# Attention with exact splits: VectorE reads PSUM or one SBUF operand, GpSimd makes every low part of the probabilities

### Which function is being tuned?

```python
h = layernorm(x, g1, be1) * (1.0 + scale_msa) + shift_msa
q, k, v = moveaxis((h @ Wqkv + bqkv).reshape(B, L, 3, H, HD), 2, 0)
attn = softmax(einsum('blhd,bmhd->bhlm', q, k) * HD ** (-0.5))
out = einsum('bhlm,bmhd->blhd', attn, v).reshape(B, L, D)
x = x + gate_msa * (out @ Wproj + bproj)
```

### What was edited?

The float32 copies `r32` and `gated` are gone. ScalarE writes only the high part from PSUM (for the normalised rows it also writes the float32 value back into the same PSUM bank). VectorE makes the low part from PSUM and the high part. A bank of PSUM is therefore free only when VectorE has read it, no longer when ScalarE has.

VectorE no longer makes low parts of probabilities: all eight pairs of a head are GpSimd's. The multiplication of the context by the inverse sums (`normalise`) moves from VectorE to GpSimd; the two halves stand in front of the pairs 1 and 5 of the next head. The two operations behind the last maximum of a head become one reduction with a negated result on VectorE and a scaling on ScalarE. The sum of the two parts of the context becomes a reduction over one operand.

```diff
@@ TensorE @@
                 if part == 0:
-                    before = order[n - 2] if n >= 2 else None
+                    before = order[n - NBANK] if n >= NBANK else None
                     if before and before[0] == "p":
-                        pe.wait_ge(gated_done, b * 8 + before[1] + 1)
+                        pe.wait_ge(x1_ready, b * 8 + before[1] + 1)
                     elif before:
-                        pe.wait_ge(bg_hi, b * NSP + sp_at[before] + 3)
+                        pe.wait_ge(bg_lo, b * NSP + sp_at[before] + 1 + NBANK)
...
-                if r in DVE_PAIRS:
-                    pe.wait_ge(lo_dve, b * (NDV * H) + NDV * h + DVE_PAIRS.index(r) + 1)
-                else:
-                    pe.wait_ge(lo_pool, b * (NPL * H) + NPL * h + POOL_PAIRS.index(r) + 1)
+                pe.wait_ge(lo_pool, b * (8 * H) + 8 * h + r + 1)
@@ ScalarE @@
-            def for_split(n, done, src, places, **func):
-
-                nc.scalar.activation(r32[n % R32][:], src, ACT.Identity, **func)
+            def high(done, places, **func):
+
                 for piece, place in places:
                     ins = nc.scalar.activation(place, piece, ACT.Identity, **func)
                 ins.then_inc(done, 1)
 
+            def high_of_norm(done, src, hi, func):
+
+                nc.scalar.activation(hi, src, ACT.Identity, **func)
+                nc.scalar.activation(src, src, ACT.Identity, **func).then_inc(done, 1)
...
+            def scale_maxima(b, h):
+                act.wait_ge(both_done, b * H + h + 1)
+                nc.scalar.activation(neg_max[:, h % 2, :], row_max[:, h % 2, :], ACT.Copy,
+                                     scale=1.0 / M_UNIT).then_inc(max_done, 1)
@@ GpSimd @@
+            def normalise(b, h, half):
+
+                n = 2 * h + half
+                pool.wait_ge(inv_done, b * (2 * H) + n + 1)
+                pool.wait_ge(sum_done, b * (2 * H) + n + 1)
+                if n == 0:
+                    pool.wait_ge(bg_full, b * NBG + bg_at["o", NT - 1, KC - 1] + 1)
+                nc.gpsimd.tensor_tensor(o_rows[:, TG * half:TG * (half + 1), h * HD:(h + 1) * HD], o_sum[half][:],
+                                        inv_l[half][:].unsqueeze(2).to_broadcast([P, TG, HD]),
+                                        ALU.mult).then_inc(o_ready, 1)
+
...
-                    for r in POOL_PAIRS:
+                    for r in range(8):
...
+                        if r == 1 and h:
+                            normalise(b, h - 1, 0)
+                        if r == 5 and h:
+                            normalise(b, h - 1, 1)
@@ VectorE @@
-            def low_of(n, done, places):
-
-                for piece, hi, lo in places(r32[n % R32][:]):
-                    ins = nc.vector.tensor_tensor(lo, piece, hi, ALU.subtract)
+            def low_of(task, src, done):
+
+                kind = task[0]
+                if kind in ("o", "x"):
+                    u, fc = task[1:]
+                    ins = nc.vector.tensor_tensor(h_lo[u][:, fc, :], src, h_hi[u][:, fc, :], ALU.subtract)
+                elif kind == "qk":
+                    c, u = task[1:]
+                    tok = slice(u * TILE, (u + 1) * TILE)
+                    ins = nc.vector.scalar_tensor_tensor(
+                        out=qk_lo[:, c, tok], in0=src, scalar=t["cols"][:, C_QK + c:C_QK + c + 1],
+                        in1=qk_hi[:, c, tok], op0=ALU.add, op1=ALU.subtract)
+                else:
+                    for (heads, hi), (_, lo) in zip(v_places(*task[1:], False), v_places(*task[1:], True)):
+                        ins = nc.vector.tensor_tensor(lo, by_heads(src)[:, :, heads], hi, ALU.subtract)
                 ins.then_inc(done, 1)
...
-                nc.vector.tensor_tensor(gated[n % 2][:], product, gate[:, 0, :], ALU.mult).then_inc(free, 1)
-                dve.wait_ge(free, free_value)
+                nc.vector.tensor_tensor(product, product, gate[:, 0, :], ALU.mult).then_inc(gated_done, 1)
+                dve.wait_ge(gated_done, b * 8 + n + 1)
                 dve.wait_ge(x_biased, b * 8 + n + 1)
-                nc.vector.tensor_tensor(xr[n % 4][:], gated[n % 2][:], xr[n % 4][:], ALU.add).then_inc(x1_ready, 1)
+                nc.vector.tensor_tensor(xr[n % 4][:], product, xr[n % 4][:], ALU.add).then_inc(x1_ready, 1)
...
-                    nc.vector.tensor_tensor(row_max[:, e, :], half_max[:, e, :, 0], half_max[:, e, :, 1],
-                                            ALU.max).then_inc(both_done, 1)
-                    dve.wait_ge(both_done, b * H + h + 1)
-                    nc.vector.tensor_scalar(neg_max[:, e, :], row_max[:, e, :], -1.0 / M_UNIT, None,
-                                            ALU.mult).then_inc(max_done, 1)
-
-            def low_part(b, h, r):
-                dve.wait_ge(exp_done, b * (16 * H) + 16 * h + 2 * r + 4)
-                flat = p32[r % RING][:].rearrange("p c n -> p (c n)")
-                nc.vector.tensor_tensor(p_lo[r % RING][:].rearrange("p c n -> p (c n)"), flat,
-                                        flat.bitcast(BF16)[:, 1::2], ALU.subtract).then_inc(lo_dve, 1)
-
-            def normalise(b, h, half):
+                    nc.vector.tensor_reduce(row_max[:, e, :], half_max[:, e, :, :], AX_X, ALU.max,
+                                            negate=True).then_inc(both_done, 1)
+
+            def row_sums(b, h, half):
...
-                nc.vector.tensor_tensor(o_sum[half][:], raw[half][:, :, HD:2 * HD], raw[half][:, :, 0:HD],
-                                        ALU.add).then_inc(sum_done, 1)
...
+                parts = raw[half][:, :, 0:2 * HD].rearrange("p g (k d) -> p g d k", k=2)
+                nc.vector.tensor_reduce(o_sum[half][:], parts, AX_X, ALU.add).then_inc(sum_done, 1)
...
-                        if r == 0 and h:
-                            low_part(b, h - 1, 7)
-                        if r == 4:
-                            low_part(b, h, 3)
+                        if r == 3 and h:
+                            row_sums(b, h - 1, 1)
                         if r == 7:
-                            if h:
-                                normalise(b, h - 1, 1)
-                            normalise(b, h, 0)
+                            row_sums(b, h, 0)
```

More of the change, by code:

```diff
@@ L72 @@
 RING = 4
-R32 = 2
 LAG = 3
-DVE_PAIRS = (3, 7)
 SM_HALVES = 2 * GPB
@@ L79 @@
 ROW_AT = 7
-POOL_PAIRS = tuple(r for r in range(8) if r not in DVE_PAIRS)
 def prologue(nc, ctx, t, dram):
@@ L265, in attention @@
     h_lo = [sb(f"h_lo{u}", [P, KC, TILE], BF16) for u in range(NT)]
-    r32 = [sb(f"r32_{i}", [P, TILE], F32) for i in range(R32)]
     qk_hi = sb("qk_hi", [P, 2 * KC, L], F16)
@@ L282, in attention @@
     gate = sb("gate_att", [P, 2, D], F32)
-    gated = [sb(f"gated{i}", [P, D], F32) for i in range(2)]
     waited = sb("waited", [P, 1], F32)
@@ L289, in attention @@
     pv = ctx.enter_context(nc.psum_tensor("pv", [P, TG, P], F32))
-    bg = [ctx.enter_context(nc.psum_tensor(f"bg{i}", [P, TILE], F32)) for i in range(2)]
+    NBANK = 2
+    bg = [ctx.enter_context(nc.psum_tensor(f"bg{i}", [P, TILE], F32)) for i in range(NBANK)]
     def work(i):
@@ L433, in window @@
             def window(b, last):
-                wait(bg_lo, b * NSP + R32)
+                wait(bg_lo, b * NSP + NBANK)
                 load_gate(b)
@@ L448, in window @@
                         if h + NST - 1 == H:
-                            wait(bg_lo, b * NSP + sp_at["qk", KC, 1] + 1 + R32)
+                            wait(bg_lo, b * NSP + sp_at["qk", KC, 1] + 1 + NBANK)
                         load_stacks(h + NST - 1)
@@ L540, in dense_piece @@
                     if task[1] % TG == 0 and part == 0:
-                        pe.wait_ge(bg_lo, b * NSP + sp_at["o", task[1] // TG, 3] + 1 + R32)
+                        pe.wait_ge(bg_lo, b * NSP + sp_at["o", task[1] // TG, 3] + 1 + NBANK)
                     mm = rows_product(out[:], task[1], U_PROJ, slice(0, D), range(2 * part, 2 * part + 2))
@@ L544, in dense_piece @@
                     if part == 0 and task[1] == 0:
-                        pe.wait_ge(bg_lo, b * NSP + sp_at["x", task[2], 3] + 1 + R32)
+                        pe.wait_ge(bg_lo, b * NSP + sp_at["x", task[2], 3] + 1 + NBANK)
                     mm = cols_product(out[:], task[1], task[2], range(2 * part, 2 * part + 2))
@@ L641, in _ @@
                     if fc >= 2:
-                        pe.wait_ge(r_hi, R_TILE * u + fc - 1)
+                        pe.wait_ge(r_lo, R_TILE * u + fc - 1)
                     transpose_chunk(s_exp[fc % 2][:], lambda g: xt[u][:, g, :], fc).then_inc(tp_full, 1)
@@ L647, in _ @@
                     if c >= 4:
-                        pe.wait_ge(r_hi, R_TILE * u + c + 1)
+                        pe.wait_ge(r_lo, R_TILE * u + c + 1)
                     elif u:
-                        pe.wait_ge(r_hi, R_TILE * u - 4 + c + 1)
+                        pe.wait_ge(r_lo, R_TILE * u - 4 + c + 1)
                     if c < 2 * KC:
```

(62 more changed lines are left out.)

26 lines of the change are left out of this document (3 added, 23 removed).

### What does the profiler show before the change?

How to read it: one execution, slowest core, us unless ns; L and a number is a source line. 1 busy time by engine, 2 the same in 40 slices (tenths; PEclk the granted TensorE clock), 3 DMA queues, 4 the chain that set the end, 5 groups by cost and what they waited for, 6 DMA issues and landing times. The chain is left out here.

```text
span 3009.1 us, 53747 instructions
## 1 busy us (share of the span) xinstructions
PE 2700.5 (90%) x19682; PEld 1429.5 (48%) x19896; DVE 2071.3 (69%) x3366; ACT 1142.4 (38%) x2047; POOL 1071.1 (36%) x600
## 2 busy tenths in 40 slices
PE   8678889779988889887776999999999999999997
PEld 5344555445554455544443444444444444444443
DVE  2459999899989999999976746533655445534554
ACT  1344756556655666645543312111122112111211
POOL 0126566556656566666651012100310012100310
PEclk7789999889999899998778999999999999999999
DMA  6022000210012000120005310010001000110001
GB/s 254 2 70 72 18 22 22 83 50 18 22 49 79 28 23 19 49 80 22 23 12 180 113 47 1 36 36 1 8 8 64 1 1 8 36 36 1 8 8 63
DMA packets 48838, 125.56 MB, mean 42 GB/s; under 512 B 9224, under 2 KB 9352, under 8 KB 43164
## 3 DMA queue, kind: packets, MB, share of 16 engines
q1 hardware_dynamic: 48576, 122.02, 12.5%
HBM read 75.70 MB, written 21.05 MB: 32 GB/s over the span
## 5 line engine op out<-in xcount | busy, mean ns | idle before, releaser
L815 POOL TENSOR_TENSOR p_lo<-p 128x1024 f16<-128x1024 f32 x384 | 781.9, 2045 | 603.0 <-ACT p L741 600.8
L741 ACT ACTIVATE p<-s_exp 128x512 f32<-128x512 f32 x1024 | 559.7, 604 | 398.7 <-PE s_exp L585 396.4
L891 DVE TENSOR_REDUCE half_max<-s_max 128x1 f32<-128x512 f32 x1024 | 655.4, 682 | 79.6 <-PE s_max L565 71.2
L1223 ACT ACTIVATE fr<-hid,cols 128x512 f32<-128x512 f32 x256 | 175.9, 687 | 967.2 <-PE hid L1173 965.3
L565 PE MATMUL s_max<-k_st,q_st 96*128 96x512 f16 x1024 | 421.0, 415 | 117.2 <-DVE half_max L891 96.6
L1306 DVE CAST a_hi<-fr 128x512 f16<-128x512 f32 x256 | 123.7, 483 | 565.3 <-ACT fr L1223 560.2
L1274 POOL TENSOR_TENSOR frstd<-fvar_eps,minus_half 128x4 f32<-128x4 f32 x25 | 25.5, 1022 | 1080.3 <-DVE fvar_eps L1336 1080.3
L1173 PE MATMUL hid<-fh_hi,wf_hi 128*128 128x512 f16 x1024 | 388.8, 380 | 6.7 <-DVE fh_lo L1308 6.7
L1173 PE MATMUL hid<-fh_hi,wf_lo 128*128 128x512 f16 x1024 | 388.6, 379 | 4.0 <-issue 0.2
L1188 PE MATMUL acc<-wf_hi,a_lo 128*128 128x512 f16 x1024 | 388.1, 379 | 3.0
L1188 PE MATMUL acc<-wf_hi,a_hi 128*128 128x512 f16 x1024 | 388.1, 379 | 0.0
(11 more groups left out here) (156 smaller groups left out, 3569.1 us busy)
## 6 DMA issues: line engine op xcount, KB each, us to landing
stage<-in_ada SPq DMA_DIRECT2D x12, 1024.0 KB, 8.5
xr<-in_x SPq DMA_DIRECT2D x40, 256.0 KB, 3.6
x_dram<-xr SPq DMA_DIRECT2D x40, 256.0 KB, 2.4
fx<-x_dram SPq DMA_DIRECT2D x10, 1024.0 KB, 4.8
fgates<-in_w SPq DMA_DIRECT2D x10, 1024.0 KB, 4.8
xt<-in_x SPq DMA_DIRECT2D x8, 1024.0 KB, 10.4
q_st<-qk_hi SPq DMA_DIRECT2D x128, 64.0 KB, 2.0
k_st<-qk_hi SPq DMA_DIRECT2D x128, 64.0 KB, 2.0
```

Source lines behind the costliest of these rows:

```text
L741: nc.scalar.activation(p32[r % RING][:, i % 2, :], s_exp[i % 2][:], ACT.Exp, scale=SCALE).then_inc(exp_done, 1)
L815: nc.gpsimd.tensor_tensor(p_lo[r % RING][:].rearrange("p c n -> p (c n)"), flat, flat.bitcast(BF16)[:, 1::2], ALU.subtract).then_inc(lo_po ...
L891: nc.vector.reduce_max(half_max[:, e, s // 2, s % 2:s % 2 + 1], s_max[s % 3][:], AX_X).then_inc(sm_free, 1)
L1223: nc.scalar.activation(r32[n % 4][:], src, func, bias=bias, scale=scale).then_inc(r32_full, 1)
```

### How long did it take before?

| what | value |
|---|---|
| time, median of 3 runs | 3006.28 us |
| span of the profiled execution | 3009.1 us |
| PE busy over the span | 2700.5 us (90%) |
| VectorE (DVE) busy | 2071.3 us (69%) |
| ScalarE (ACT) busy | 1142.4 us (38%) |
| GpSimd (POOL) busy | 1071.1 us (36%) |
| reduction to row maxima, DVE L891, 128x512 | 1024 times, 682 ns each |
| low part of a pair of probabilities on GpSimd, L815, 128x1024 | 384 times, 2045 ns each |
| the same on VectorE, L903 | 128 times, 1862 ns each |
| small matmuls, raw copies, sums and scaling of the context | twice in each of the 64 heads |

### What was expected?

The prediction took VectorE to set the pace in the attention. From 3006 us it took 125 (waits), 10 (attention's ends) and 15 (clock), and added 10 (dense banks): about 2866 us, range 2800 to 2930.

### Faster or slower?

Run time went down by 3.4%.

The changed kernel took 2909.49 us (median of 4 runs, 2895.08 to 2915.87), the kernel before 3009.34 us beside it: a ratio of 0.966, 95% interval 0.963 to 0.968. The time lies within the predicted range (2800 to 2930), 43 us above the predicted 2866 us; the gain is 100 us.

What follows compares the result with a forecast made beforehand.

Steps and rivals of the forecast that it cites:

- VectorE's load: In the attention VectorE was said to set the pace, busy for 368 of 400 us between 500 and 900 us.
- waits for maxima and for the row of maxima: In the heads TensorE loses about 157 us to maxima not yet reduced and negated maxima; 80% returns, 125 us.
- both ends of the attention: End of the attention and first projections, where ScalarE drops a copy and VectorE's split halves: 10 us gained.
- TensorE's clock: Fewer pauses lift the granted clock from 0.92, and from 0.82 in the last stretch: 15 us gained.
- waits for the two dense banks: Longer hold of the two banks, in heads with one transposed chunk in each slot: about 10 us lost.
- 6 of about 20 us per head: VectorE work removed per head: two low parts, two scalings, slow small operations behind the last maximum, and dense splits made shorter.
- GpSimd as the second limit: GpSimd needs 286 us per batch, where a batch takes about 346; only the last batch, with little dense work, ends on it.
- The way to a slower kernel that I named: GpSimd falls behind in heads with three sums, ScalarE holds exponentials up: 1 us per head beyond the gain, 3070 us; slower: 0.05.

### Why was the prediction right and where it was wrong?

The time, 2909.5 us, lies in the range of 2800 to 2930 us around the forecast of 2866 us. The reason given for it, VectorE's load, was wrong, and the terms of the sum were off in both directions, which partly cancelled:

| term | forecast | measured |
|---|---|---|
| waits for maxima and for the row of maxima | 125 us gained | 114 us gained |
| both ends of the attention | 10 us gained | 0.5 us gained |
| TensorE's clock | 15 us gained | 52 us less busy time |
| waits for the two dense banks | 10 us lost | 48 us lost |
| waits for low parts of pairs | no term | 25 us lost |

The measured terms add up to 93 of the 100 us. That the time fell into the range is in part luck: the clock gave 37 us more than forecast, where waits that were small or missing in the sum took 63 us.

**The main cause of the gain: VectorE no longer runs operations that collide with GpSimd in the path of a head.** VectorE's operations with two operands in SBUF, and its scalings from SBUF to SBUF, can stand still while GpSimd works, most of them until the GpSimd instruction that they met ends; its reductions, and its operations with one operand in PSUM, do not (the splits from PSUM took 0.67 to 0.75 us each). In the kernel before, a maximum over 8 columns took 886 ns in the mean, between 166 and 1773; as a reduction of one operand it takes 170 ns. Two unused small operations per head, put into the changed kernel, cost nothing when they read one operand (2910.2 us against 2909.5) and 39 us when they read two (2948.9), in the same place; they took 165 and 809 ns each.

The Trainium skill, "SBUF — State Buffer", section "Who interferes with whom", says that VectorE has one port pair of its own and shares a second with GpSimd, that a VectorE instruction with two SBUF inputs contends with a GpSimd instruction that reads SBUF, that a scaling can contend too, and that a reduction never does. The traces agree on these three kinds: the maximum over two operands took 886 ns in the mean and the scaling 407 (166 and 171 at the least), the reduction in the maximum's place 170, and the untouched reductions from PSUM stay at 0.68 to 0.69 us in each kernel.

**"VectorE's load sets the pace, and 6 of about 20 us per head go" was the wrong reason.** The count of the load was near: VectorE's busy time over the heads fell by 5.3 us per head (1249.1 to 908.0 us in 64 heads). But of the 368 of 400 us that VectorE was busy before, part was standing still, and the load itself was not the limit. With the two low parts per head moved from VectorE to GpSimd and nothing else changed, the kernel took 3060.6 us, 50 us more than before, and VectorE's busy time stayed (2071.3 and 2080.5 us): GpSimd works longer, and the scaled maxima took 982 instead of 407 ns, the sums 1006 instead of 294 ns. I had the row with 0.83 us for 8 elements in front of me and booked it as a slow operation that goes away, without asking what made it slow.

**The terms were added, and they are not additive.** In the kernel before, the new end of a head alone (one reduction in place of the two-operand maximum, the scaling on ScalarE) brought 21 us and all pairs on GpSimd alone lost 50 us; added up, the two make a slower kernel. In the other direction, the changed kernel with the old end of a head took 3005.1 us, with the low parts of two of eight pairs back on VectorE 3020.1 us, and with the sum and the scaling of the context back on VectorE as two-operand operations 2989.9 us: each loses 80 to 111 us, most of the gain of 100 us or all of it. Clear one operation, and the next colliding one in VectorE's order inherits the wait; load GpSimd more, and each that is left waits longer. Moving work to GpSimd pays only once the colliding operations in the path are gone, and clearing one of them may pay little until the others in the path are cleared.

**That 80% of TensorE's waits for maxima and rows, 125 us, come back: about right.** They fell from 159.5 to 45.7 us, by 114 us.

**15 us for the clock was too small.** TensorE's busy time fell by 52 us for the same matmuls. The mean granted clock rose from 0.930 to 0.950 of full speed (2.4 GHz), and over the heads of the last batch from 0.83 to 0.95, while the pauses at each head's end shrank. Score matmuls went from 415 to 397 ns.

**10 us lost to the longer hold of the two dense banks was too small, and this is the largest shortfall.** TensorE now waits 50 us for splits that free a bank. With splits and residual put back into SBUF the kernel took 2891.9 us, 18 us less than the changed one, although the splits then collide (1.37 us instead of 0.68 us in the mean for those of the normalised rows and the context). So this part of the change costs 18 us net, and without it the gain was 119 us against the kernel before.

**GpSimd as the second limit: right as a mechanism, missing from the sum.** I wrote that the last batch would end on GpSimd, and gave no time for it. TensorE's waits for low parts of pairs rose from 13 to 38 us. From the fifth head of the last batch on GpSimd runs without a gap, four pairs in 7.45 us and a scaling, twice per head: 15.5 us per head, where one took 18.1 us before. In the changed kernel's timeline of GpSimd there:

```profile
1424.27 0.40 POOL L805 TENSOR_TENSOR o_rows<-o_sum,inv_l 128x128 f32<-128x128 f32 x1
1424.62 7.45 POOL L824 TENSOR_TENSOR p_lo<-p 128x1024 f16<-128x1024 f32 x4
1432.03 0.40 POOL L805 TENSOR_TENSOR o_rows<-o_sum,inv_l 128x128 f32<-128x128 f32 x1
```

The 2.0 us that I took for a pair was itself lengthened by collisions; it is 1.86 us from start to start.

**10 us at both ends of the attention: next to nothing.** The tail gave 3 us, and the start of the heads moved by 3 us the other way.

**The way to a slower kernel that I named did not come about:** it was that ScalarE would wait for the context that GpSimd scales late, and it does not in the changed kernel's trace. The real danger was another: the same move of pairs to GpSimd, without the other parts, is the one that is slower.

What stays open: how the 39 to 111 us that collisions cost in these kernels split into waits and clock; how much of them comes from operations that TensorE waits for and how much from those that only stand ahead of the next maxima in VectorE's order; and how far the changed kernel would gain if the banks were released early without colliding splits. Nor was the collision tested that the changed kernel still has: the scaling that normalises `x`, from SBUF to SBUF, takes 1.49 us in the mean over the first 1640 us, 0.53 us at the least.

### What carries over to other kernels?

Look for VectorE operations whose duration varies by multiples at one shape (here 171 to 1892 ns), and lay GpSimd's timeline beside them: busy time on either engine can be waiting on the other. Where GpSimd is kept busy, let VectorE's operations in the path read PSUM, or make them reductions of one SBUF operand (over a strided view for a sum or maximum of two; a scaling from SBUF to SBUF has one operand and collides all the same), all of them at once, and judge such parts together, since one alone may show nothing or a loss. Leave those off the path as they are when clearing them holds a scarce PSUM bank longer: that alone cost 18 us here.

### What did the runs show of the hardware that was not expected?

- A waiting VectorE operation is sometimes not let in when the GpSimd instruction that it met ends. With the old end of a head put back into the changed kernel, 110 of the 113 small operations that waited did so for that one instruction, mostly with GpSimd's next one directly behind it; three waited 7.33 us each, until GpSimd ran out of work, with instructions of GpSimd that started after them going first. The changed kernel has three such waits too, each 7.0 us, in the scaling that normalises `x`:

```profile
281.80 7.04 DVE L866 TENSOR_SCALAR xt<-xt,mv,rstd 128x512 f32<-128x512 f32 x1
```

  The Trainium skill, "SBUF — State Buffer", section "SBUF: two separate sides", has whichever starts first hold the shared pair for its whole instruction and the other block; by that rule the wait would end with one instruction, at most 1.9 us here. The 110 agree, the three go beyond it, and what sets them apart stays open.
- The collision runs both ways. GpSimd's scaling of 128x128 took 1.38 us in the median where VectorE made low parts of pairs beside it, 0.39 us at the least (0.40 us in the median of the changed kernel), and its sums of 128x512 went from 1.68 us before to 1.27 us in the changed kernel.
- Undisturbed, VectorE makes the low part of a pair in 1.21 us (its minimum before), GpSimd in 1.89 us. In the changed kernel the faster engine is still the wrong one: two of eight pairs back on VectorE cost 111 us.
- The kernel with two pairs back on VectorE spread over 46 us in 10 runs (2993.57 to 3039.32), the one before over 9 us in 19.
